# Regrouping value products and first scores in the interleaved second attention of a decoder layer

### What is the reference?

```python
def _block_sparse_attn(Q, K, V):          # Q, K, V: 4, 16, 512, 16
    nb = S // BS                          # BS = 128, G = 1
    scale = 1.0 / math.sqrt(Dh)
    loc_s = jnp.einsum('bhnqd,bhnkd->bhnqk', Qb, Kb) * scale
    loc_p = jax.nn.softmax(loc_s, axis=-1)
    out = jnp.einsum('bhnqk,bhnkd->bhnqd', loc_p, Vb)
    ...
    cross_s = jnp.einsum('bhnqd,bhnkd->bhnqk', Qb, Kw) * scale
    cross_s = jnp.where(kmask[None, None, :, None, :], cross_s, -jnp.inf)
    cross_p = jax.nn.softmax(cross_s, axis=-1)
    out = out + jnp.einsum('bhnqk,bhnkd->bhnqd', cross_p, Vw)
```

### What does the change do?

In a half that runs both stages, even units run first scores, then probabilities, as before; odd units run probabilities, then first scores. Both value products of a pair run one behind the other in the even unit that follows it. In the last half, without first scores, only the value products are regrouped. The amount of work and every wait are the same; the two stages become local functions.

```diff
+                def first_scores(u):
+                    p, n = u // NT, u % NT
+                    k0, nb = max(n - 1, 0), 3 if 0 < n < NT - 1 else 2
...
+                    if u >= 2:
+                        pe.wait_ge(s["a_red"], UNITS * a + u - 1)
+                    for j in range(2):
+                        m = nc.tensor.matmul(ps[:, 2 * ((u + flip) % 2) + j, 0:nb * P],
+                                             q_stack[0:96, ha * HALF + PAIRS * j + p, n * P:(n + 1) * P],
+                                             k_stack[0:96, ha * (HALF // 2) + p, k0 * P:(k0 + nb) * P],
+                                             start=True, stop=True)
+                    m.then_inc(s["a_ps"], 1)
...
+                def probabilities(u):
+                    g, i, p = u // 8, (u // 2) % NT, hc * (HALF // 2) + 2 * (u // 8) + u % 2
+                    bank = 2 if a is None and u % 2 else 4
+
+                    old = u - 1 if a is not None else u - 2
+                    waits = old >= 0 or (a is not None and full)
+                    if waits:
+                        pe.wait_ge(s["b_exp"], 2 * (UNITS * c + old) + 1)
...
+                    nc.tensor.matmul(ps[:, bank, 256:512].rearrange("p (h q) -> p h q", h=2),
+                                     k_stack[0:100, p, i * P:(i + 1) * P], qv[0:100, :, i * P:(i + 1) * P],
+                                     start=True, stop=True).then_inc(s["b_ps"], 1)
+                    if waits:
+                        pe.wait_ge(s["b_exp"], 2 * (UNITS * c + old) + 2)
...
                 for u in range(UNITS):
-                    if a is not None:
...
+                    if a is not None and (c is None or u % 2 == 0):
+                        first_scores(u)
                     if c is not None:
...
-                        if u >= 2:
-                            (pv_local, pv_sides)[u % 2](u // 2 - 1)
+                        probabilities(u)
+                        if a is not None and u % 2:
+                            first_scores(u)
+                        if u and u % 2 == 0:
+                            pv_local(u // 2 - 1)
+                            pv_sides(u // 2 - 1)
                 if c is not None:
                     pv_local(UNITS // 2 - 1)
                     pv_sides(UNITS // 2 - 1)
```

More of the change, by code:

```diff
@@ L1804, in pv_sides @@
                     last.then_inc(s["pv_done"], 1)
+                def first_scores(u):
+                    p, n = u // NT, u % NT
+                    k0, nb = max(n - 1, 0), 3 if 0 < n < NT - 1 else 2
+                    if u == 0:
+                        pe.wait_ge(stacked[ha], 16 * (KEY_DMAS + (LATE_DMAS if ha else 0)) * (b + 1))
+                    if ha and u == UNITS // 2:
+                        pe.wait_ge(stacked_late, 16 * LATE_DMAS * (b + 1))
+                    if not ha and u < 2:
+                        pe.wait_ge(s["sel_act"], 2 * b + u + 1)
+                        pe.wait_ge(s["sel_dve"], 2 * b + u + 1)
+                    if done is not None and u < 2:
+                        if u or flip:
+                            pe.wait_ge(s["ln_res"], done - 1 + u)
+                    if u >= 2:
[6 more added lines that the diff above has]
+                    m.then_inc(s["a_ps"], 1)
+                    if ahead is not None and u < UNITS - 6:
+                        keep_clock(1)
+                    elif ahead is not None:
+                        if u == UNITS - 6:
+                            pe.wait_ge(s["xa_split"], 2 * ahead + 2)
+                        project1_piece(2 * (u - UNITS + 6))
@@ new lines, in probabilities @@
+                def probabilities(u):
[5 more added lines that the diff above has]
+                        pe.wait_ge(s["b_exp"], 2 * (UNITS * c + old) + 1)
+                    sides = side_blocks(i)
+                    at = hc * HALF + p % PAIRS
+                    qv = q_stack[:, at:at + PAIRS + 1:PAIRS, :]
+                    nc.tensor.matmul(ps[:, bank, 256:512].rearrange("p (h q) -> p h q", h=2),
[3 more added lines that the diff above has]
+                        pe.wait_ge(s["b_exp"], 2 * (UNITS * c + old) + 2)
+                    w = 2 * len(sides) * P
+                    nc.tensor.matmul(ps[:, bank + 1, 0:w].rearrange("p (h n q) -> p h n q", h=2, q=P),
+                                     k_stack[0:98, p, i * P:(i + 1) * P],
+                                     qv[0:98, :, :].rearrange("p h (n q) -> p h n q", q=P)[:, :, sides[0]:sides[-1] + 1:2, :],
+                                     start=True, stop=True).then_inc(s["b_ps"], 1)
+                    if u == 2 and v2 is not None:
+                        pe.wait_ge(s["v2_out"], v2)
@@ L1837, in half @@
-                    if c is not None:
[L1838 to L1860, removed]
-                            (pv_local, pv_sides)[u % 2](u // 2 - 1)
```

### What does the profiler show before the change?

The page is one execution under the profiler, slowest core; times in us unless marked ns, Lnnn a source line. Parts: engine busy times, 40 slices in busy tenths (PEclk is TensorE's granted clock), DMA queues, the critical chain, the costliest instruction groups (busy, mean ns, idle before and its releaser), DMA issues.

```text
span 785.6 us, 15903 instructions
## 1 busy us (share of the span) xinstructions
PE 725.9 (92%) x4982; PEld 598.1 (76%) x4983; DVE 518.3 (66%) x946; ACT 411.1 (52%) x966; POOL 257.9 (33%) x231
## 2 busy tenths in 40 slices
PE   7688999999999999999999499999999999999981
PEld 5666766877686757659998398888888888888870
DVE  3758788788878776666874257566666665665672
ACT  1231556556645663564241144666766766666652
POOL 5663212052215101200247522333333333333262
PEclk9989999999999999999999599999999999999995
DMA  9742332404040524005500217881221221221261
GB/s 293 11 147 50 63 88 66 86 28 125 26 83 27 148 84 85 6 10 207 182 28 15 17 34 255 269 242 34 40 36 31 40 39 28 40 40 27 35 200 41
DMA packets 53386, 64.89 MB, mean 83 GB/s; under 512 B 16096, under 2 KB 42464, under 8 KB 52448
## 3 DMA queue, kind: packets, MB, share of 16 engines
q1 hardware_dynamic: 44896, 53.82, 25.6%
q0 software_dynamic: 8448, 10.53, 7.9%
HBM read 46.16 MB, written 18.03 MB: 82 GB/s over the span
## 4 chain that ended last, share of the span: by engine, by line
PE 80%; DVE 8%; issue 5%; DMA 2%; POOL 2%; ACT 2%; POOLq 0%; DVEq 0%; SPq 0%; ACTq 0%
PE ps L273 35%; PE ps L2037 15%; PE ps L1826 6%; PE ps L2022 4%; PE ps L1800 3%; PE ps L1854 3%; PE ps L1786 3%; PE ps L1848 2%; PE ps L1875 2%; PE ps L1582 1%; DMA row_sum<-yw,tab_f 1%; PE ps L1997 1%; PE ps L1577 1%; PE ps L1769 1%; DVE mx L1214 1%
## 5 line engine op out<-in xcount | busy, mean ns | idle before, releaser
L2037 PE MATMUL ps<-we,hT 128*128 x624 | 141.2, 379 | 0.1
L2037 PEld LDWEIGHTS ps<-we,hT 128*128 128x128 f32 x624 | 115.6, 190 | 14.7 <-issue 0.5
L1214 DVE TENSOR_REDUCE mx<-ps 128x4 f32<-128x512 f32 (+1 forms) x128 | 103.4, 818 | 20.4 <-PE ps L1826 19.1
L639 POOL DMA_INDIRECT row_sum<-yw,tab_f x36 | 57.1, 1587 | 157.2 <-issue 133.4
L908 ACT ACTIVATE hT<-ps,b1T 128x128 f32<-128x128 f32 x312 | 84.9, 384 | 42.0 <-PE ps L2022 42.0
L1455 DVE COPY hp<-ps 128x512 f32<-128x512 f32 x78 | 53.7, 691 | 56.5 <-PE ps L273 56.5
L802 ACT ACTIVATE pT<-ps 128x256 f32<-128x256 f32 x128 | 49.2, 385 | 68.9 <-PE ps L1848 59.4
L1826 PE MATMUL ps<-k_stack,q_stack 96*128 96x256 f32 (+1 forms) x256 | 69.4, 352 | 2.7 <-DVE res L1082 1.5
L273 PE MATMUL ps<-xT_s,ws_s 128*128 128x256 f32 x384 | 54.3, 293 | 12.0 <-issue 11.7
L972 DVE TENSOR_TENSOR home_even<-we,home_even 128x1024 fp32r<-128x1024 f32 x40 | 47.2, 1221 | 23.5 <-ACT home_even L689 23.5
L805 ACT ACTIVATE pT<-ps 128x256 f32<-128x256 f32 (+1 forms) x128 | 62.3, 487 | 0.1
(11 more groups left out here) (264 smaller groups left out, 1354.5 us busy)
## 6 DMA issues: line engine op xcount, KB each, us to landing
we<-in_w SPq DMA_DIRECT2D x16, 1024.0 KB
k_stack<-k_rows SPq DMA_DIRECT2D x24, 256.0 KB, 4.9
k_rows<-k_s SPq DMA_DIRECT2D x16, 256.0 KB, 2.1
q_stack<-q_rows SPq DMA_DIRECT2D x48, 64.0 KB, 5.4
x_raw<-in_xT SPq DMA_DIRECT2D x4, 512.0 KB, 4.7
XW<-in_x SPq DMA_DIRECT2D x4, 512.0 KB, 8.7
c_raw<-in_cT SPq DMA_DIRECT2D x4, 512.0 KB, 5.1
q_rows<-q_s SPq DMA_DIRECT2D x8, 256.0 KB, 2.7
```

Source lines behind the costliest of these rows:

```text
L639: pool.indirect_dma_start(out=row_sum, out_offset=bass.IndirectOffsetOnAxis(ap=rows_of_tile[:, t:t + 1], axis=0), in_=yw[:, q, :], in_offs ...
L1214: nc.vector.tensor_reduce(mx[:, i, 2 * p:2 * p + 2, r0:r0 + nb], ps[:, 2 * ((u + flip) % 2):2 * ((u + flip) % 2) + 2, 0:nb * P].rearrange( ...
L2037: m = nc.tensor.matmul(ps[:, 6, 0:D], hT[:, c, :], w[:, bass.ds(e, 1), KD * HID + c * D:KD * HID + (c + 1) * D].rearrange("p o n -> p (o n)"),
```

### How fast was the old version?

| | before |
|---|---|
| time, median of 3 | 779.57 us (776.71 to 779.90) |
| span of the profiled execution | 785.6 us |
| its mean granted TensorE clock | 0.969 |
| PE busy | 725.9 us (92%) |
| DVE busy | 518.3 us (66%) |
| ACT busy | 411.1 us (52%) |

### What was predicted before the run?

TensorE's in-order stream was taken to pace the seven two-stage halves, VectorE close behind. Saved passages at 0.25 us a pair gave 16 us at most, cut to about 0.14 x 56 = 8 us: 771.5 us, range 763 to 781.

### Faster or slower?

Run time went up by 0.66%.

| | before | after |
|---|---|---|
| time, median of 4 | 778.14 us (776.52 to 779.90) | 783.09 us (782.76 to 783.59) |
| ratio to before | | 1.0066, 95% interval 1.0047 to 1.0085 |
| span of the profiled execution | 785.6 us | 781.5 us |

The account below looks back on a forecast made before the run.

Parts of the forecast that it names:

- A passage into and out of the products costs about 0.25 us: Around TensorE's 32-column value products: 0.08 us extra going in, up to 0.23 us going out, taken as 0.25 us a pair.
- Not all of it arrives: In the seven two-stage halves: of 16 us at most, about 0.14 x 56 = 8 us are won.
- The limit in the prediction: VectorE waits only 19.1 us for first scores over 128 reductions, so at most 0.15 us a unit can be taken.
- Wide pairs limited, narrow ones free: Single probability banks keep wide pairs from falling much under 2.4 us: 0.1 us won there, 0.25 us for narrow pairs.
- The losing branch in the prediction: VectorE paces the halves; odd scores 0.34 us later idle it, 19 us lost, about 790 us; chance of slower 0.16.

### Why was the prediction wrong?

The forecast was 771.5 us, a gain of 8 us; the kernel went from 778.14 to 783.09 us, ratio 1.0066 (1.0047 to 1.0085).

The words used here: a half is 16 units of work, and seven halves run two stages side by side. In each unit TensorE makes first scores, of which VectorE takes the maxima, and, for the half before, probabilities, which ScalarE exponentiates. Each pair of units ends in value products, local and side ones, which use TensorE in strips of 32 columns. The change has two parts: the pairing (both value products of a pair run together in the even unit that follows it) and the swap (in odd units the probabilities run ahead of the first scores).

**Main cause of the outcome: a bank handover that the pairing made tight.** The first four pairs of a half accumulate side products in PSUM bank 7; VectorE copies them out, and pair 4 begins the bank anew. Before, pair 4's side products ran in unit 11, and the copy, queued on VectorE behind the maxima of unit 9, was long done. Pairing moved them to unit 10, while the copy stayed where it was. The maxima ahead of the copy also came later in TensorE's stream: in the third half they began 0.90 us ahead of the probabilities of unit 10 before, and 0.15 us ahead of them after. TensorE takes its instructions in order, so all that followed stood too: the step from the probabilities of unit 10 to those of unit 11 grew from about 1.15 us to 1.89 to 2.23 us, once in each of seven halves. With the copy alone taken one unit earlier, and TensorE's order left as changed (the early-copy kernel), the kernel took 779.08 us, ratio 1.0001 (0.9983 to 1.0019). With the side products of that one pair put back into unit 11 it took 779.8 us, ratio 1.0020 (1.0002 to 1.0038). So by the ratios the handover is worth 1.0066 - 1.0001 = 0.65% or 5 us, the whole measured loss; by the medians (779.08 against 777.34 us for the kernel before beside it, 0.22%) about two thirds of it. The traces agree: from the probabilities of unit 10 to those of unit 13 the seven halves took 25.9 us before, 31.9 us after the change and 26.8 us with the early copy, so 5.1 us go with it.

**The step that failed.** It put this wait at nothing. The prediction priced what the move removes (passages into and out of the 32-column products) and what it delays (odd first scores), but never asked what the moved side products wait for in their new place. The wait for the copy is in the code (`os_out` in `pv_sides`), and VectorE's place for that copy (`u == 9`) is not in the diff at all. It could have been found without a run.

**A passage into and out of the products costs about 0.25 us: held, a little low.** Where all products are 128 wide, two separate groups took 2 x (0.21 + 0.36) = 1.14 us before, from the last probability matmul to the products and from there to the next scores. Regrouped, in the third half, it is 0.23 + 0.24 + 0.34 = 0.81 us (last probability matmul at 174.16, local products 174.39, side products 174.63, next probabilities 174.97), 0.33 us less a pair. TensorE's weight loads show the passages as idle time without a releaser, here behind side products of 128 and of 256 columns in the kernel before:

```profile
209.38 0.30 PEld L1826 LDWEIGHTS ps<-k_stack,q_stack 96*128 96x128 f32 x2 [0.20 <-issue]
...
214.64 0.30 PEld L1826 LDWEIGHTS ps<-k_stack,q_stack 96*128 96x128 f32 x2 [0.41 <-issue]
```

Such idle time fell from 32.1 to 6.4 us between 85 and 345 us, though some of it stands under another name after the change. The idle time agrees with the Trainium skill, TensorEngine Tiling (Array Packing), section Key Properties, by which a change of tiling mode drains TensorE.

**"Not all of it arrives", 8 of 16 us: wrong size.** The prediction left 0.14 us a pair, held down by the one pair of probability banks that ScalarE must empty and by VectorE's little idle time. With the handover out of the way the ratio is 1.0001, with an interval that ends at 0.9983, a gain of 1.3 us at most. The traces of the kernel before and of the early-copy kernel show where the 8 us stayed. From the probabilities of unit 0 to those of unit 14, with the same work between them in both, the seven halves took 120.1 us before and 116.1 us with the early copy. That is 4.0 us less: five halves won 5.0 us, 0.14 us a pair, as forecast, and two lost 1.0 us. But from the probabilities of unit 14 to the first ones of the next half they took 130.5 us before and 134.9 us with the early copy, 4.4 us more. The third half shows it: L1848 and L1845 are the probabilities of unit 14 and the first ones of the next half, L1228 is VectorE's first step behind its last maxima. Before:

```profile
179.53 0.28 PE L1848 MATMUL ps<-q_stack,k_stack 100*128 100x256 f32 x1
...
181.84 0.24 DVE L1228 TENSOR_REDUCE ncross<-mx 128x32 f32<-128x96 f32 x1
...
197.62 0.28 PE L1848 MATMUL ps<-q_stack,k_stack 100*128 100x256 f32 x1
```

and with regrouping and early copy:

```profile
179.75 0.28 PE L1845 MATMUL ps<-q_stack,k_stack 100*128 100x256 f32 x1
...
182.91 0.24 DVE L1228 TENSOR_REDUCE ncross<-mx 128x32 f32<-128x96 f32 x1
...
198.68 0.28 PE L1845 MATMUL ps<-q_stack,k_stack 100*128 100x256 f32 x1
```

Counted from the half's first probabilities (162.28 and 163.70), unit 14's came 1.20 us sooner (16.05 instead of 17.25 us), but L1228 only 0.35 us sooner (19.21 instead of 19.56 us), and from L1228 to the next half it took the same, 15.78 and 15.77 us. VectorE was busy for 18.56 of the 19.56 us before and for 18.19 of 19.20 us with the early copy, so it was idle for 1.0 us both times. What TensorE saved became a longer lag of VectorE at the end of the half. The limit in the prediction, 19.1 us of VectorE's waits spread over all units as 0.15 us each, was an average and hid this: the third and fifth half had 1.0 us to give, and gave none. This is read from the traces; no run took work off VectorE. From the start of one half to the start of the next, the first, third and fifth half gained 0.2 to 0.4 us each and the seventh 0.5 us, the second, fourth and sixth lost 0.9, 0.7 and 0.2 us, and over all seven the sum is (337.76 - 86.74) - (336.62 - 85.97) = +0.37 us. The waits put down to ScalarE between 85 and 345 us are 27.7 us with the early copy and 6.9 us before, but some of the rise is a renamed passage.

**Wide pairs limited, narrow ones free: not borne out.** A pair is wide where its side probabilities have 512 columns and not 256. In the first half, the pairs from unit 2 on (wide, wide, narrow, narrow, wide, wide) took 2.59, 2.77, 2.27, 2.29, 2.38 and 2.78 us before, and 2.13, 2.67, 2.45, 1.96, 2.48 and 2.47 us with regrouping and early copy. Gains and losses stand mixed, as the width of the value products in a pair is that of the pair before. The first of these pairs is a wide one and fell to 2.13 us, under the 2.4 us that the prediction took for its floor.

**The losing branch in the prediction was the wrong one.** It had VectorE pacing the halves and late odd scores starving it all along, for 790 us. The pacing does show at the ends of the halves; the starving is not the cause of the loss. VectorE does wait more for first scores after the change (27.3 us instead of 19.1 us), but with the odd scores early again, the value products paired and the copy early, the kernel took 786.7 us, ratio 1.0093 (1.0060 to 1.0126): not faster but slower than with late scores. And with late odd scores alone, value products as before, it took 791.39 us, ratio 1.0156 (1.0120 to 1.0191). The two parts of the change need each other. As far as the traces tell, what counts is the spacing of the probability matmuls: with one pair of banks, a step of 0.75 to 0.86 us ends in waits for ScalarE, and the long step beside it (1.5 to 2.3 us) does not win them back. Pairing alone and swap alone each make one short and one long step; together they make two of about 1.2 us again, which is what the kernel before had. That the single pair of banks is the reason is argued from these steps and waits; no run gave the probabilities a second pair.

**Another suspicion fell as well.** The gap between halves seemed to have grown by 0.57 us through late last scores. With the first scores of unit 15 put ahead again the kernel took 782.7 us, ratio 1.0062 (1.0039 to 1.0085): start to start, the first, third and fifth half are as long as without that edit. The next half does begin later, by 0.8 us from the probabilities of unit 14, but behind VectorE's backlog and not for the place of these scores.

**Open.** Why the second and fourth half lose in the early-copy kernel is read from the trace and was not tested. Both have GpSimd's 2.4 us additions (L449) beside VectorE's products (L1195). In the early-copy kernel one product in each of them took 2.47 and 2.60 us instead of 0.41 us, and the step from unit 5 to 6 took 2.44 and 2.59 us there against 1.60 and 1.95 us before. The second half:

```profile
125.31 2.37 POOL L449 TENSOR_TENSOR a_s<-x_raw,a_s 128x1024 fp32r<-128x1024 f32 x1
...
125.50 2.47 DVE L1195 TENSOR_TENSOR prod<-XW,u_row 128x256 f32<-128x256 f32 x1
...
128.62 0.62 PE L1822 MATMUL ps<-k_stack,q_stack 96*128 96x384 f32 x2 [0.44 <-DVE mx L1214]
```

Before the change two products were stretched in each of these halves (0.80 and 2.00 us, 1.16 and 1.99 us), so the stretching is not new. Its length differs from one execution to the next: in the profiled kernels with pairing and swap the step from unit 5 to 6 took 1.97 to 2.02 us where the product took 1.88 to 1.93 us, and 2.44 to 2.60 us where it took 2.47 to 2.62 us. About half a microsecond of each of these two losses is therefore how the engines met in the one execution that was profiled. The last half, without first scores, took 13.55 us from its first to its last probabilities with the early copy, against 13.21 us before; after the change its unit 10 waits 0.86 us for ScalarE's copy out of bank 6, which the early copy on VectorE leaves as it is. Whether two pairs of probability banks would let the saved passages through was not tried.

### To carry to other kernels

When work on an in-order engine is moved forward, list every semaphore that the moved piece waits for and find where its producer stands in its own engine's queue: a buffer handover that had a unit of slack can become the longest wait of the loop, and the line that sets it need not be in the diff. Look at the one-off steps of a loop (the unit in which an accumulator changes hands), not only at its steady state. Count a saving at the point that the next stage waits for, and not in the middle of the loop: here TensorE was 1.2 us ahead in unit 14, and the engine behind it, with 1.0 us idle in the whole half, handed on 0.35 us of that. And where a stage has a single buffer, look at the shortest step between its uses and not at the mean: two orders with the same work and one short step each took 0.9% and 1.6% longer than the even one.

### What did the runs show of the hardware?

- A full-width weight load behind 32-column products stands idle: 0.2 us behind products of 128 columns and 0.41 us behind products of 256, with no releaser in the trace of the kernel before. Local and side products directly behind one another, both in strips, start 0.24 us apart.
- A VectorE product of 128x256 that takes 0.41 us alone took 1.88 to 2.62 us while GpSimd ran a 128x1024 addition of 2.4 to 2.6 us (0.66 to 1.16 us for a product that met its start). With one VectorE instruction stretched so, the first scores two units later wait for the maxima queued behind it.
